# Layer 0's attention as a software pipeline, its output products moved to both ends of the first experts, and the single tiles spread

## Chip, cores and metric

The kernel runs on one core of a Trainium2 chip. The metric is the device time of one execution in microseconds (us), less is better. A core has a matrix engine (TensorE, PE in the rows), a vector engine (VectorE, DVE), an engine for activations (ScalarE, ACT), a general one (GpSimd, POOL) and one that issues transfers (SyncE, SP). Each runs its own list of instructions in order, and they wait for each other by semaphores. Tiles lie in on-chip memory; the results of TensorE go to eight banks called PS, 128 x 512 numbers each.

## What is computed

All numbers are float32. Two layers, each an attention-like mixer times the silu of a mixture of experts, added to x:

```python
x = L0_attn_x                                  # 32 x 256 tokens of D = 128
xn = _layernorm(x, axis=-1)
s = _L0_attn_ref(xn, ...)                      # linear attention, below
g = _silu(_L0_ffn_ref(xn, ...))                # top-1 of 8 experts, F = 512, relu
x = x + s * g
xn = _layernorm(x, axis=-1)
s = _L1_attn_ref(xn, ...)                      # a recurrence in chunks of 32
g = _silu(_L1_ffn_ref(xn, ...))                # top-2 of 8 experts, F = 512, gelu
x = x + s * g

def _L0_attn_ref(x, Wq, Wk, Wv, Wo):           # 16 heads of 8
    Q, K, V = x @ Wq, x @ Wk, x @ Wv
    Qf, Kf = elu(Q) + 1, elu(K) + 1            # = min(exp(.), 1) + max(., 0)
    Kv = einsum('bhlm,bhln->bhmn', Kf, V)      # sums over the 256 tokens
    K1 = sum(Kf, axis=tokens)
    out = (Qf Kv) / (Qf K1 + 1e-6)             # per head
    return out @ Wo
```

## The kernel before

The 64 tiles of 128 tokens are taken in 16 **groups** of four (G = 16, GT = 4), and in eight **pairs** of groups. The stages follow each other; a barrier of all engines stands behind the attention and another behind the merge.

**Attention of layer 0** (0 to 165 us). For each group TensorE transposes the normed tokens (`turn`, L560, four groups ahead), multiplies them with the weights of K and V (`project`, four products of 256 columns, L598) and of Q (L600, one bank), forms the sums over tokens (`sums`, L610), applies them to the queries (`apply`, L619), transposes the divided result (`turn_back`, L627), multiplies it with Wo (`final`, L633), and forms the gate's logits (`logits`, L575, in odd groups with `ranks`, L567 and L568). ScalarE takes the exponentials and copies V (`exps`, L919 to L921), copies the transposed tiles (`keep_turned`, L900), the transposed result (`keep_out`, L926) and the product with Wo into S (`keep_s`, L930), norms tokens (`normalize`, L894), and in groups 3 and 7 takes square roots (`root`, L888), for which it loads another table. VectorE masks the sums (`mask`, L1462), makes the features of keys and queries (`phi`, L1449 to L1456), divides (`divide`, L1469 to L1473), and does the routing: `choose`, `count` and `slots` (L1259 to L1264, the row numbers at which a pair's tokens go to their experts). GpSimd sends each tile's rows to a buffer in HBM sorted by expert (L499); its sends of a pair wait for that pair's `slots`.

TensorE's list for group g is project(g+1), sums(g), turn_back(g-1), turn(g+4), apply(g), final(g-1), logits(g+4).

**Experts** (165 to 314 us in layer 0, 677 to 947 in layer 1). Tiles of 256 rows (whole: 31 in layer 0, 63 in layer 1) and of 128 rows (singles: nine in each layer, the odd half blocks of the eight experts) are worked on in turn, all whole tiles first, then the singles. TensorE turns the rows of tile t+2 (L687), multiplies tile t+1 with the first weights (hidden, L697) and tile t with the second (result, L709). VectorE writes the destinations of the rows (`DST`, L1614, L1617) and adds bias and result; GpSimd stores by an indirect transfer to ybuf (L445). SP loads rows and both weights of each tile, 256 KB each, in a ring of four. The results lie in a ring of two, so the result of t waits for the store of t-2, and the destinations of t for that of t-4:

```python
if not (isinstance(t, int) and t < WB):
    v.wait_ge((f.y_out0, f.y_out1)[q % 2], stored_at(la, t, q, use, WB))
```

**Merge** (314 to 380 us). In eight pairs the sorted results are fetched back; VectorE multiplies them with S (`gate`, L1299), adds x (L1303) and takes norm statistics (L1309 and small steps); ScalarE roots, norms (`apply`, L864) and copies (`keep`, L872); TensorE transposes (L528) and forms the next gate's logits (L537). Then follow the recurrence (to 676 us), layer 1's experts and the combination (to 995).

## Time and profile before

| | us |
|---|---|
| median of three runs (lowest, highest) | 996.84 (994.31, 998.26) |
| the profiled execution | 997.4 |
| its span, from the first instruction to the last | 995.1 |
| mean granted clock of TensorE | 0.916 of full speed |
| attention of layer 0, until the barrier lets go | 165.3 |
| experts of layer 0, to their last result | 314.2 |
| merge, to 380 | 65.8 |
| recurrence, to 677.4 | 297.4 |
| experts of layer 1, to 947 | 269.6 |
| combination | 48.1 |

The granted clock is a share of 2.4 GHz: 1.00 is the upper level, 0.50 is 1.2 GHz, and a mean between them says that a stretch had both. Busy shares are means over a stretch; which engine ends a wait is read from the timelines, where the brackets behind a row give the idle time before it and what ended it.

### The profile page before, as it was taken

The numbers are of one execution on the slowest core, as the hardware profiler recorded it, in microseconds if no ns is written. First come the engines' busy times: TensorE is split into PE (matmuls) and PEld (weight loads), VectorE is DVE, ScalarE is ACT, GpSimd is POOL, SyncE is SP. The second block draws the span as 40 slices with busy tenths as digits, with TensorE's granted clock in tenths as the row PEclk, the third lists the DMA queues.
The fourth block names the chain that finished last, engine by engine and source line by source line (L and its number), as shares of the span: only waits on it lengthen the run. The fifth ranks groups of instructions, "written<-read, shape, count | busy, mean of one in ns | idle before, by whom it ended". The sixth has DMA issues, their size and how long they took to land.

```text
span 995.1 us, 20613 instructions
## 1 busy us (share of the span) xinstructions
PE 850.0 (85%) x5482; PEld 770.1 (77%) x5482; DVE 677.8 (68%) x1859; ACT 486.8 (49%) x1117; POOL 513.1 (52%) x503
## 2 busy tenths in 40 slices
PE   5998995999995497879999999998999999999700
PEld 4778884899984496768888888887899999999700
DVE  7677784655553978898999999995444444444456
ACT  6477642767764572124444444434344443434356
POOL 2336462455552001477888888771455454545435
PEclk9899997999998556889999999998999999999965
DMA  6931015677775201011111111044677777777678
GB/s 176 387 129 42 25 57 147 190 202 215 211 205 165 109 1 42 22 46 43 50 44 54 43 56 45 30 125 126 193 209 208 212 206 207 210 210 195 193 229 285
DMA packets 152225, 137.97 MB, mean 139 GB/s; under 512 B 14254, under 2 KB 124812, under 8 KB 150892
## 3 DMA queue, kind: packets, MB, share of 16 engines
q1 hardware_dynamic: 139436, 111.05, 38.7%
q0 software_dynamic: 12736, 26.31, 7.7%
q8 instruction: 22, 0.36, 0.2%
q14 instruction: 31, 0.25, 0.1%
HBM read 90.92 MB, written 42.19 MB: 134 GB/s over the span
## 4 chain that ended last, share of the span: by engine, by line
PE 52%; DVE 19%; issue 10%; DMA 7%; ACT 6%; POOL 3%; SPq 2%; DVEq 1%; POOLq 1%; ACTq 0%; PEldq 0%
PE PS L697 15%; PE PS L709 15%; PE PS L759 5%; PE PS L780 4%; DVE ARENA L1765 3%; DMA ybuf<-ARENA,DST 3%; DMA ARENA<-ybuf 2%; PE PS L598 2%; POOL disp L499 2%; DVE XN L1806 2%; PE PS L781 2%; ACT XN_ROWS L864 2%; PE PS L687 2%; DVE B L1781 2%; PE PS L537 1%
## 5 line engine op out<-in xcount | busy, mean ns | idle before, releaser
L445 POOL DMA_INDIRECT ybuf<-ARENA,DST x206 | 197.8, 960 | 238.8 <-DVE ARENA L1681 126.7
L1001 ACT ACTIVATE ARENA<-PS,ARENA 128x256 f32<-128x256 f32 (+1 forms) x448 | 167.6, 456 | 167.5 <-PE PS L697 135.0
L697 PE MATMUL PS<-ARENA,XN 128*128 128x256 f32 (+1 forms) x896 | 204.3, 372 | 12.8 <-issue 7.4
L709 PEld LDWEIGHTS PS<-XN,ARENA 128*128 128x128 f32 x1648 | 200.8, 193 | 5.7 <-ACT ARENA L1001 1.1
L709 PE MATMUL PS<-XN,ARENA 128*128 128x128 f32 x1648 | 203.2, 276 | 0.7 <-ACT ARENA L1001 0.7
L697 PEld LDWEIGHTS PS<-ARENA,XN 128*128 128x128 f32 x896 | 156.2, 194 | 34.6 <-issue 13.4
L780 PE MATMUL PS<-XN,TOEP 128*128 128x256 f32 x512 | 153.6, 382 | 1.5 <-POOL XN L2027 1.5
L2036 POOL DMA_INDIRECT disp<-XN_ROWS,POS x128 | 128.5, 1004 | 38.4 <-issue 38.4
L2027 POOL TENSOR_TENSOR XN<-ARENA 128x1024 f32<-128x1024 f32 x48 | 92.2, 1949 | 94.7 <-ACT ARENA L1075 94.1
L781 PEld LDWEIGHTS PS<-XN,TOEP 128*128 128x128 f32 x512 | 97.6, 191 | 13.0
L499 POOL DMA_INDIRECT disp<-XN_ROWS,POS x64 | 63.6, 993 | 82.3 <-DVE POS L1264 60.7
L781 PE MATMUL PS<-XN,TOEP 128*128 128x128 f32 x512 | 98.4, 274 | 0.0
L780 PEld LDWEIGHTS PS<-XN,TOEP 128*128 128x128 f32 x512 | 78.1, 193 | 3.3 <-POOL XN L2027 2.4
L1639 DVE COPY ARENA<-COLS 128x4 f32 x112 | 24.6, 219 | 63.0 <-issue 58.8
L759 PE MATMUL PS<-WT,ARENA 128*128 128x128 f32 x384 | 52.4, 299 | 16.7 <-DVE ARENA L1765 16.7
L759 PEld LDWEIGHTS PS<-WT,ARENA 128*128 128x128 f32 x384 | 49.7, 212 | 20.5 <-DVE ARENA L1765 13.5
L1075 ACT ACTIVATE ARENA<-PS 128x512 f32<-128x512 f32 x48 | 25.4, 598 | 73.5 <-PE PS L759 73.5
L687 PE MATMUL PS<-IDENT,ARENA 128*128 128x128 f32 x206 | 42.5, 283 | 10.7 <-ACT ARENA L991 8.4
L1781 DVE TENSOR_TENSOR ARENA<-PS,ARENA 128x1024 f32<-128x1024 f32 x32 | 39.0, 1220 | 13.1 <-PE PS L781 13.1
L1681 DVE TENSOR_TENSOR ARENA<-PS,ARENA 128x256 f32<-128x256 f32 (+1 forms) x72 | 29.2, 406 | 26.7 <-PE PS L709 26.3
L1765 DVE SCALAR_TENSOR_TENSOR ARENA<-ARENA,COLS 128x512 f32<-128x512 f32 x64 | 43.9, 747 | 1.4
L1787 DVE TENSOR_REDUCE ARENA<-B 128x128 f32<-128x1024 f32 x32 | 38.9, 1214 | 0.6
(277 smaller groups left out, 1382.6 us busy)
## 6 DMA issues: line engine op xcount, KB each, us to landing
XN<-in_L_ffn_w SPq DMA_DIRECT2D x144, 256.0 KB
XN<-in_L_ffn_W SPq DMA_DIRECT2D x80, 256.0 KB
ARENA<-disp SPq DMA_DIRECT2D x94, 130.0 KB, 2.3
disp<-XN SPq DMA_DIRECT2D x10, 1040.0 KB, 15.9
ARENA<-ybuf SPq DMA_DIRECT2D x32, 256.0 KB, 4.5
X<-in_L_attn_x SPq DMA_DIRECT2D x16, 256.0 KB, 4.5
ARENA<-ybuf SPq DMA_DIRECT2D x8, 512.0 KB, 5.3
ARENA<-XN_ROWS SPq DMA_DIRECT2D x16, 256.0 KB, 2.6
```

Source lines behind the costliest of these rows:

```text
L445: pool.indirect_dma_start(out=ybuf, out_offset=bass.IndirectOffsetOnAxis(ap=DST[:, q, h:h + 1], axis=0), in_=F_Y[q % 2][:, h, :], in_offse ...
L499: pool.indirect_dma_start(out=disp[0], out_offset=bass.IndirectOffsetOnAxis(ap=POS[:, 0, tile:tile + 1], axis=0), in_=XN_ROWS[:, tile, :], ...
L687: last = pe.transpose(PS[:, par, h * P:(h + 1) * P], rows[:, h, :], IDENT[:])
L697: last = pe.matmul(PS[:, 2 + 2 * par + c // 2, (c % 2) * SLOT:(c % 2) * SLOT + n], F_W1[q][:, c * P:(c + 1) * P], F_X[par][:, 0:n], start= ...
L709: last = pe.matmul(PS[:, 6 + par, h * D:(h + 1) * D], F_H[par][:, c, h * P:(h + 1) * P], F_W2[q][:, c, :], start=(c == 0), stop=(c == FC - 1))
L759: last = pe.matmul(PS[:, 1 + i, j * D:(j + 1) * D], R_MIX[:, i, j * P:(j + 1) * P], WT[:, i, :], start=True, stop=True)
L780: pe.matmul(pv, TOEP[:, 4 * c + h, 0:P], kv, start=True, stop=False)
L781: last = pe.matmul(pv[:, 1::2, :], TOEP[:, 4 * c + h, P:2 * P], kv[:, 0::2, :], start=False, stop=True)
L1001: last = nc.scalar.activation(F_H[par][:, c, 0:n], PS[:, 2 + 2 * par + c // 2, (c % 2) * SLOT:(c % 2) * SLOT + n], func, bias=F_PAR[par][: ...
L1765: last = v.scalar_tensor_tensor(out=R_MIX[:, i, :].rearrange("p (s t) -> p s t", s=2), in0=R_XX.rearrange("p (s t) -> p s t", s=2), scalar ...
L2027: pool.tensor_tensor(KV[par].rearrange("p (a m n) -> p a m n", n=HN, m=HN)[:, of_heads, :, :], k.unsqueeze(2).to_broadcast([P, HEADS, HN, ...
L2036: pool.indirect_dma_start(out=disp[1], out_offset=bass.IndirectOffsetOnAxis(ap=POS[:, i, tile:tile + 1], axis=0), in_=XN_ROWS[:, tile, :], ...
```

## The change

1. **Attention.** turn_back and final leave the loop; `divide` writes its result, not yet multiplied with Wo, into S. TensorE's list for group g becomes sums(g), turn(g+4), project(g+1), apply(g), logits(g+4). The projection of Q writes to two banks in turn (1 and 7) and has a semaphore of its own. ScalarE loses keep_out and keep_s and gains a Relu of K, so that VectorE makes the features of the keys from two tiles in on-chip memory, in one step at the end of its list for the group before. `divide` of group g-1 stands at the head of VectorE's list for g.
2. **Output products.** For each pair eight transposes, a copy on ScalarE, eight products with Wo, and a copy on VectorE back into S (`ahead`). Pairs 0 and 1 stand behind the attention loop, ahead of the barrier; pairs 2 to 7 behind the experts of layer 0, where VectorE has the copies of pairs 2 to 5 ahead of its first gate, and those of 6 and 7 ahead of the second and third.
3. **Singles.** They stand at tiles 7, 11, ... 39 of layer 0 and 7, 15, ... 71 of layer 1. The loops unroll eight tiles instead of four.
4. **Results.** A ring of four results and of eight destinations. A result waits for the store of t-4; destinations wait for none.
5. **First loads.** SP issues the first weights of four tiles before it waits for the sent rows, then four loads of rows.

TensorE's list for one group in the middle of the attention (PS are the result banks, ARENA the work tiles, WA the weights), before:

```order
L598 MATMUL PS<-WA,ARENA 128x256 x4
L600 MATMUL PS<-ARENA,WA 128x512
L610 MATMUL PS<-ARENA 128x144 x4
L627 MATMUL PS<-IDENT,ARENA 128x128 x4
L560 MATMUL PS<-IDENT,XN_ROWS 128x128 x4
L619 MATMUL PS<-ARENA 128x144 x4
L633 MATMUL PS<-WA,ARENA 128x128 x4
L575 MATMUL PS<-COLS,ARENA 128x8 x4
```

and after:

```order
L685 MATMUL PS<-ARENA 128x144 x4
L633 MATMUL PS<-IDENT,XN_ROWS 128x128 x4
L670 MATMUL PS<-WA,ARENA 128x256 x4
L675 MATMUL PS<-ARENA,WA 128x512
L695 MATMUL PS<-ARENA 128x144 x4
L648 MATMUL PS<-COLS,ARENA 128x8 x4
```

Sums (L685) now stand first; the next group's projections of K and V (L670) and Q (L675) behind the transposes (L633); L627 and L633 of before are gone.

VectorE's list at the start of the merge (L1679 and L1757 are the last results of the experts, L1299 and L1371 the gate), before:

```order
L1679 TENSOR_TENSOR ARENA<-PS,ARENA 128x128 x2
L1299 TENSOR_TENSOR ARENA<-ARENA,S 128x1024
L1303 TENSOR_TENSOR X<-ARENA,X 128x1024
L1309 BN_STATS ARENA<-X 128x6 x8
L1147 TENSOR_TENSOR ARENA<-ARENA 128x8
```

and after:

```order
L1757 TENSOR_TENSOR ARENA<-PS,ARENA 128x128
L1361 COPY S<-PS 128x1024 x4
L1371 TENSOR_TENSOR ARENA<-ARENA,S 128x1024
L1375 TENSOR_TENSOR X<-ARENA,X 128x1024
L1381 BN_STATS ARENA<-X 128x6 x8
```

Four copies of 128x1024 (L1361) stand between the last result and the first gate; one more stands ahead of the second gate, and one ahead of the third.

TensorE's list around singles in layer 0 (turn, hidden, result; a single's hidden products have 128 columns, and its result four products). Before, at the end of the stage:

```order
L687 MATMUL PS<-IDENT,ARENA 128x128
L697 MATMUL PS<-ARENA,XN 128x128 x4
L709 MATMUL PS<-XN,ARENA 128x128 x8
L687 MATMUL PS<-IDENT,ARENA 128x128
L697 MATMUL PS<-ARENA,XN 128x128 x4
L709 MATMUL PS<-XN,ARENA 128x128 x4
```

and after, at the first single:

```order
L745 MATMUL PS<-IDENT,ARENA 128x128 x2
L755 MATMUL PS<-ARENA,XN 128x128 x4
L767 MATMUL PS<-XN,ARENA 128x128 x8
L745 MATMUL PS<-IDENT,ARENA 128x128 x2
L755 MATMUL PS<-ARENA,XN 128x256 x4
L767 MATMUL PS<-XN,ARENA 128x128 x4
L745 MATMUL PS<-IDENT,ARENA 128x128 x2
L755 MATMUL PS<-ARENA,XN 128x256 x4
L767 MATMUL PS<-XN,ARENA 128x128 x8
```

The single (hidden L755 with 128x128, result L767 x4) now has a whole tile's products on either side.

The diff, cut to its core:

```diff
+FIRST_SINGLE, PERIOD = 7, (4, 8)
+ROUND = 8
+OUT_EARLY = 2
+Q_BANKS = (1, 7)
...
+def single(la, t):
+    n = t - FIRST_SINGLE
+    return n // PERIOD[la] if n >= 0 and n % PERIOD[la] == 0 else None
...
-        F_Y = [t4(HALVES, D) for _ in range(2)]
+        F_Y = [t4(HALVES, D) for _ in range(WB)]
...
+        def pe_out(pe, first, end):
+            def turn_out(i):
+                pe.wait_ge(AT.out_made, 2 * i + 2)
+                pe.wait_ge(AT.ot_kept, i)
+                for j in range(PT):
+                    last = pe.transpose(PS[:, 2 + j // GT, j % GT * P:(j % GT + 1) * P], S[:, i * PT + j, :], IDENT[:])
+                last.then_inc(AT.o_turned, 1)
+            def out_weights(i):
+                pe.wait_ge(AT.ot_kept, i + 1)
+                if i >= 2:
+                    pe.wait_ge(s_ahead, i - 1)
+                for j in range(PT):
+                    last = pe.matmul(M_S[i % 2][:, j, :], M_OT[i % 2][:, j, :], WA[:, 3, :], start=True, stop=True)
+                last.then_inc(AT.s_made, 1)
+            turn_out(first)
+            for i in range(first, end):
+                if i + 1 < end:
+                    turn_out(i + 1)
...
+                out_weights(i)
...
             def project(g):
-                pe.wait_ge(AT.phi_made, g)
                 pe.wait_ge(AT.v_made, g)
...
+                last.then_inc(AT.kv_made, 1)
+                if g >= 2:
+                    pe.wait_ge(AT.phi_made, g - 1)
+                pe.matmul(PS[:, Q_BANKS[g % 2], :], WA[:, 0, :], xt.rearrange("p a b -> p (a b)"),
+                          start=True, stop=True).then_inc(AT.q_made, 1)
             def sums(g, par):
-                pe.wait_ge(AT.phi_made, g + 1)
+                pe.wait_ge(AT.phik_made, g + 1)
...
+        def ahead(v, i):
+            v.wait_ge(AT.s_made, i + 1)
+            v.tensor_copy(pair(S, i), M_S[i % 2]).then_inc(s_ahead, 1)
...
             def gate(i):
                 v.wait_ge(got[i % YB], 16 * (i // YB + 1))
+                v.wait_ge(s_ahead, i + 1)
...
+            for i in range(OUT_EARLY, PAIRS - 2):
+                ahead(v, i)
             for i in range(PAIRS + 1):
+                if i in (1, 2):
+                    ahead(v, PAIRS - 3 + i)
...
+            def keys(g, par):
+                act.wait_ge(AT.kv_made, g + 1)
+                act.wait_ge(AT.phik_made, g)
+                nc.scalar.activation(A_E, kv[:, :, 0, :], ACT.Exp)
+                nc.scalar.activation(A_R, kv[:, :, 0, :], ACT.Relu).then_inc(AT.rk_made, 1)
+                nc.scalar.activation(A_VA[par][:, :, 0:D], kv[:, :, 1, :], ACT.Copy).then_inc(AT.v_made, 1)
...
+            def phi_keys(g, par):
+                v.wait_ge(AT.rk_made, g + 1)
+                v.scalar_tensor_tensor(out=A_KF[par], in0=A_E, scalar=1.0, in1=A_R, op0=ALU.min, op1=ALU.add
+                                       ).then_inc(AT.phik_made, 1)
...
-                if not (isinstance(t, int) and t < WB):
-                    v.wait_ge((f.y_out0, f.y_out1)[q % 2], stored_at(la, t, q, use, WB))
...
-                if not (isinstance(t, int) and t < 2):
-                    v.wait_ge((f.y_out0, f.y_out1)[par], stored_at(la, t, q, use, 2))
+                if not (isinstance(t, int) and t < WB):
+                    v.wait_ge(y_out[q % WB], stored_at(la, t, q, use, WB))
...
+            for t in range(WB):
+                first_weights(sp, 0, t)
             for s in (D0.sent0, D0.sent1):
                 sp.wait_ge(s, 16 * GT * G // 2)
```

## Rows read from the trace of the kernel before

**Rows 1.** The page: busy time of each engine, its share of the span, instructions.

```profile
PE 850.0 (85%) x5482; PEld 770.1 (77%) x5482; DVE 677.8 (68%) x1859; ACT 486.8 (49%) x1117; POOL 513.1 (52%) x503
```

**Rows 2.** Stages: length; busy PE, PEld, DVE, ACT, POOL (instructions); clock; DMA share; GB/s.

```profile
36.11:130.27 94.16, 87.35 (x582) 77.82 (x581) 73.97 (x230) 64.65 (x150) 49.27 (x60) 0.96 0.30 115
...
180.00:286.80 106.80, 105.04 (x725) 98.67 (x726) 57.95 (x211) 73.09 (x194) 54.16 (x57) 1.00 0.73 206
286.80:314.20 27.40, 22.65 (x170) 20.86 (x169) 13.25 (x59) 15.27 (x54) 11.16 (x13) 0.94 0.63 181
314.20:332.60 18.40, 0.01 (x1) 0.00 (x0) 10.89 (x38) 5.02 (x12) 1.90 (x2) 0.54 0.60 236
332.60:380.00 47.40, 41.49 (x192) 40.53 (x192) 37.87 (x137) 30.31 (x71) 0.00 (x0) 0.50 0.00 1
690.00:920.00 230.00, 227.58 (x1568) 212.70 (x1567) 108.45 (x436) 94.59 (x242) 115.50 (x121) 1.00 0.75 206
920.00:947.00 27.00, 21.24 (x170) 19.11 (x167) 11.60 (x59) 11.48 (x37) 10.92 (x12) 1.00 0.65 182
```

**Rows 3.** Timeline of TensorE in one attention group; idle before in brackets.

```profile
110.41 0.60 PE L627 MATMUL PS<-IDENT,ARENA 128*128 128x128 f32 x4
110.85 0.60 PE L560 MATMUL PS<-IDENT,XN_ROWS 128*128 128x128 f32 x4
...
112.27 1.05 PE L633 MATMUL PS<-WA,ARENA 128*128 128x128 f32 x8
113.16 0.96 PE L575 MATMUL PS<-COLS,ARENA 128*128 128x8 f32 x8
```

**Rows 4.** Timelines of ScalarE and TensorE around a square root.

```profile
61.02 0.60 ACT L930 ACTIVATE S<-PS 128x512 f32<-128x512 f32 x1 [0.76 <-PE PS L633]
...
59.83 1.16 PE L633 MATMUL PS<-WA,ARENA 128*128 128x128 f32 x8 [1.68 <-ACT ARENA L926]
...
62.94 3.57 PE L598 MATMUL PS<-WA,ARENA 128*128 128x256 f32 x8
```

**Rows 5.** Timeline of VectorE: one of the two minimum steps of a group.

```profile
110.99 0.42 DVE L1449 TENSOR_SCALAR ARENA<-ARENA 128x512 f32<-128x512 f32 x1
```

**Rows 6.** Timeline of GpSimd, then the chain that ended last, end of the attention.

```profile
138.03 0.98 POOL L499 DMA_INDIRECT disp<-XN_ROWS,POS  x1 [4.36 <-DVE POS L1264]
...
157.60 2.31 DMA disp<-XN_ROWS,POS
159.99 5.31 POOLq L280
```

**Rows 7.** Timeline of TensorE: the first single of layer 0.

```profile
286.83 0.27 PE L687 MATMUL PS<-IDENT,ARENA 128*128 128x128 f32 x1
286.94 1.06 PE L697 MATMUL PS<-ARENA,XN 128*128 128x128 f32 x8
287.83 1.95 PE L709 MATMUL PS<-XN,ARENA 128*128 128x128 f32 x16
```

**Rows 8.** Timeline of TensorE: whole tiles and a single of layer 1.

```profile
687.11 1.89 PE L697 MATMUL PS<-ARENA,XN 128*128 128x256 f32 x8
...
690.84 1.89 PE L697 MATMUL PS<-ARENA,XN 128*128 128x256 f32 x8
...
916.44 1.89 PE L697 MATMUL PS<-ARENA,XN 128*128 128x256 f32 x8
...
928.52 1.13 PE L697 MATMUL PS<-ARENA,XN 128*128 128x128 f32 x8 [3.11 <-issue]
```

**Rows 9.** Timeline of VectorE at the start of the merge.

```profile
321.66 1.22 DVE L1299 TENSOR_TENSOR ARENA<-ARENA,S 128x1024 f32<-128x1024 f32 x1 [7.08 <-DMA ARENA<-ybuf]
...
326.79 1.22 DVE L1299 TENSOR_TENSOR ARENA<-ARENA,S 128x1024 f32<-128x1024 f32 x1
```

**Rows 10.** Timelines of ScalarE and TensorE in the merge.

```profile
337.58 1.00 ACT L872 ACTIVATE ARENA<-PS 128x1024 f32<-128x1024 f32 x1
...
332.62 1.97 PE L528 MATMUL PS<-IDENT,XN_ROWS 128*128 128x128 f32 x8 [18.41 <-ACT XN_ROWS L864]
```

More of the change, by code:

```diff
@@ L95, in all, with blocks @@
         return self.base + self.n
-def blocks(la, t):
-    return 1 if isinstance(t, int) and t >= WHOLE[la] else HALVES
+def single(la, t):
+    n = t - FIRST_SINGLE
+    return n // PERIOD[la] if n >= 0 and n % PERIOD[la] == 0 else None
+def blocks(la, t, q):
+    if isinstance(t, int):
+        return HALVES if single(la, t) is None else 1
+    return 1 if q % PERIOD[la] == PERIOD[la] - 1 else HALVES
 def stored(la, t):
-    return 16 * sum(blocks(la, u) for u in range(t % 2, t + 1, 2))
+    before = stored(0, TILES[0] - WB + t % WB) if la else 0
+    return before + 16 * sum(blocks(la, u, u % ROUND) for u in range(t % WB, t + 1, WB))
 def stored_at(la, t, q, use, back):
@@ L111, in stored_at, with near, of_singles, of_whole @@
         return stored(la, t - back)
-    return 16 * HALVES * (2 * use + q // 2 - back // 2 + 1)
+    like, n = q + 2 * ROUND, ROUND
+    each = (stored(la, like + n - back) - stored(la, like - back)) * WB // n
+    return use * each + stored(la, like - back) - like // WB * each
+def near(la, t, q, use, by):
+    return t + by, (q + by) % ROUND, use + (q % WB + by) // WB
+def of_singles(table, la):
+    n = PERIOD[la]
+    first = FIRST_SINGLE + 1 - n
+    return table[:, first:first + n * SINGLES].rearrange("p (a b) -> p a b", b=n)[:, :, n - 1]
+def of_whole(table, numbers, la):
+    n = PERIOD[la]
+    first = FIRST_SINGLE + 1 - n
+    pieces = [(table[:, 0:first], numbers[:, 0:first])] if first else []
+    return pieces + [(table[:, first:first + n * SINGLES].rearrange("p (a b) -> p a b", b=n)[:, :, 0:n - 1],
+                      numbers[:, first:first + (n - 1) * SINGLES].rearrange("p (a b) -> p a b", b=n - 1))]
 def program(nc, a, out):
@@ L713, in body @@
             def body(t, q, use):
-                turn(t + 1, (q + 1) % WB, use + (q + 1) // WB)
+                turn(*near(la, t, q, use, 1))
                 hidden(t, q, use)
-                result(t - 1, (q - 1) % WB, use + (q - 1) // WB)
+                result(*near(la, t, q, use, -1))
             if la:
@@ L971, in act_linear_attention @@
             normalize(3)
-            exps(0, 0)
+            keys(0, 0)
+            queries(0, 0)
             keep_turned(3)
@@ L1527, in dve_linear_attention @@
             count(0)
-            phi(0, 0)
+            phi_keys(0, 0)
             for g in range(G):
                 body(g)
+            for i in range(OUT_EARLY):
+                ahead(v, i)
             wv = WT[:, 1, :].rearrange("p (h m) -> p h m", m=HN)
@@ L1684, in body @@
             def body(t, q, use):
-                e = inputs(t + 1, (q + 1) % WB, use + (q + 1) // WB)
-                result(t - 1, (q - 1) % WB, use + (q - 1) // WB)
-                out_bias(e, t + 1, (q + 1) % WB)
-                if isinstance(t, int) and 1 <= t <= WB:
-                    (ends, rows_of, past, singles)[t - 1]()
+                e = inputs(*near(la, t, q, use, 1))
+                result(*near(la, t, q, use, -1))
+                out_bias(e, *near(la, t, q, use, 1)[0:2])
+                if not isinstance(t, int):
+                    return
+                if t == 1:
+                    ends()
+                    rows_of()
+                if t == 2:
+                    past()
+                if t == 3:
+                    singles()
             if la:
```

248 lines of the change are left out of this document (120 added, 128 removed).

## The prediction

> **What bounds the kernel now.** I read the page first, then the table of stages, then the timeline of each engine in the stages that the change touches. The page says that TensorE is busy 85% of the span, VectorE 68% and ScalarE 49% [rows 1]. That is a mean over unlike stages, and the table by stage splits it [rows 2]. In layer 0's attention, eleven groups from 36.11 to 130.27 took 94.16 us (8.56 each), with TensorE busy 87.35, VectorE 73.97 and ScalarE 64.65: TensorE leads, and the others are not far behind. Whole expert tiles run TensorE without a gap (105.04 of 106.80; 227.58 of 230.00). The nine singles at the end of each expert stage are different: TensorE is busy 22.65 of 27.40 and 21.24 of 27.00. Between layer 0's experts and the merge's first product, TensorE does nothing for 18.40 us, and its granted clock is 0.50 afterwards.
>
> The sum is made against the profiled execution, 997.4 us (a span of 995.1 and 2.3 around it), which lies 0.6 above the median of 996.84. I carry the difference over unchanged.
>
> **The attention groups.** In one group [rows 3] TensorE issues turn_back (L627, 110.41 to 110.85, 0.44) and final (L633, 112.27 to 113.16, 0.89); both leave the loop, 1.33 per group. TensorE's own work per group falls from 87.35/11 = 7.94 to 6.61. On ScalarE the copies L926 and L930 (0.60 each, as in [rows 4]) go and a Relu of the same 128x512 shape comes, so 64.65/11 = 5.88 falls to about 5.3. VectorE loses one of its 128x512 minimum steps (0.42 [rows 5]): 73.97/11 = 6.72 falls to 6.3. TensorE remains the largest at 6.61.
>
> The waits that are left: before, 94.16 - 87.35 = 6.8 us in eleven groups was idle, 0.62 each. The largest piece belongs to the groups with a square root, for which ScalarE loads another table and then the old one again: TensorE waited 1.68 for its copy [rows 4]. Those loads stay. The new order itself has slack: the projection of the next group now stands behind this group's sums, so while ScalarE and VectorE make the features of the keys (three steps of about 0.6), TensorE has the queries, apply and the logits, more than 2. But VectorE at 6.3 is now almost level with TensorE, so I add 0.2 of waits per group: 6.61 + 0.62 + 0.2 = 7.43, times 11 = 81.8, a gain of 12.4. Bounds: without any idle 6.61 x 11 = 72.7 (a gain of 21); if VectorE's and ScalarE's latencies set the pace, about 8.2 per group (a gain of 4).
>
> What ends the stage isn't TensorE but GpSimd. Its last sixteen row sends run without a pause from 138.03 to the last landing at 157.60 + 2.31 = 159.91, then 5.31 of queue drain until the barrier at 165.3 [rows 6]. They are released by the slot numbers of pair 6 (VectorE L1264), 7.8 after its group began at 130.27. In the new order that group begins with the sums instead of with the next projections (of 768 columns, some 2.6), and mask and queries come before the slots as before: I take 2.5 as gain. Ahead of the first group the new Relu adds 0.5. Together **-14** (from -6 to -19). Pairs 0 and 1 of the output products stand behind the loop on TensorE and VectorE, some 8 us, beside GpSimd's 27 us of sends and drain: they cost nothing, and would cost at most those 8 if the sends were not last.
>
> The new Relu on ScalarE: both its table loads and the other engine's work matter. The program's order has as many table loads after as before, so I cost it at one ACTIVATE of 0.6 only. The Trainium skill ("ScalarE: Activation LUTs", Rules for kernel authors) speaks against it: it wants relu on VectorE, not on ScalarE. By that rule the loop would pay some 0.5 per group on ScalarE for nothing, and if ScalarE were the bound the sum would end 11 x 0.5 = 5.5 higher, near 979 instead of 973. The rows say that ScalarE has the most free time of the three in this loop, and I go by them.
>
> **Start of layer 0's experts.** Weights of four tiles are now requested ahead of the wait for the rows, and no longer between them; in the chain [rows 6] the start stands behind GpSimd's drain, not behind weights. **-0.4** (0 to -2).
>
> **Whole tiles.** Destinations no longer wait for old stores, and a result waits for a store four tiles back. What of VectorE's waits for stores reaches TensorE is seen in its pace: hidden(2) to hidden(62) of layer 1 took 916.44 - 687.11 = 229.33, 3.82 per tile, where neighbours without a wait stand 690.84 - 687.11 = 3.73 apart [rows 8]. That is 60 x 0.09 = 5.5 us of waits in layer 1, and 31 x 0.09 = 2.8 in layer 0 if it is alike there. I take about half: **-1.5** and **-3** (0 to -2.8, 0 to -5.5).
>
> **Singles.** One single is a turn of 0.11, hidden products of 0.89 (from start to start [rows 7]) and as many result products, 1.89 of TensorE; nine are 17.0. At the end they take 27.4 [rows 2], of which 1.78 (twice 0.89) is the last whole tile's result: 25.6. There each single follows another and waits for VectorE and stores (one gap of 3.11 with no matmul [rows 8]). Between whole tiles a single's hidden products stand ahead of a whole tile's result (1.78), and its result behind a whole tile's hidden products (3.73 - 1.78 - 0.22 = 1.73), so its steps on ScalarE and VectorE are covered. Gain 25.6 - 17.0 = 8.6 less 1 for the tail, which stays: **-7.7** (0 to -8.6) in layer 0. In layer 1 27.0 likewise gives **-7.2** (0 to -8.2). DMA's share of 0.73 to 0.75 [rows 2] goes to about 0.82, since four tiles' weights come in 13.1 us instead of some 14.5.
>
> **The merge.** Call T the end of layer 0's experts (314.2). Before, the fetched rows arrive and the first gate starts at 321.66, T + 7.5 [rows 9]. Now VectorE must first copy the products of pairs 2 to 5, in order, before the first gate, and all later gates, norm steps and ScalarE's chain queue behind. Per pair TensorE needs eight transposes (0.88 by the turn's 0.11 each) and eight matmuls of 128 columns (1.78, as a whole tile's result), 2.66; ScalarE's copy is 1.00 [rows 10], VectorE's 1.22 by the gate of the same size [rows 9]. TensorE arrives from the experts at full clock and never stops. The first transposes and copies take 3; four products with three transposes between them 4 x 1.78 + 3 x 0.88 = 9.8; so the last matmul for pair 5 ends at T + 13, with waits between engines 13.5, its copy at T + 14.75. The first gate moves by +7.3. The copies of pairs 6 and 7 lie in the first pairs, where VectorE runs from gate to gate without idle (326.79 - 321.66 = 5.13): 2 x 1.22. **+9.7** (from +7 to +22). The recurrence and the combine are unchanged: 0.
>
> **Sum:** -14 - 0.4 - 1.5 - 7.7 + 9.7 - 3 - 7.2 = -24.1; 997.4 - 24.1 = 973.3, about **973** at the median.
>
> **Rivals.** First, the merge's products run at half clock. For it: the same kind of transposes and small matmuls run at 0.50 in 332.6 to 380 with TensorE mostly busy [rows 2], eight transposes taking 1.97 [rows 10]. Against: those come after 18 us of nothing. Price 4 x 2.66 more before the first gate and about 2 after: +12, time **985**.
>
> Second, the attention keeps its pace: it is a chain through ScalarE and VectorE that TensorE's work only fills. For it: VectorE is busy 73.97 and ScalarE 64.65 of 94.16, and neither loses as much as TensorE. Against: TensorE's 87.35 there leaves no room for a chain without it. A gain of 4 instead of 14: **983**.
>
> Third, the attention gains more: the idle 0.62 per group goes too, -20 or -21 instead of -14: **966**.
>
> Fourth, the singles give nothing, because what holds them is their own chain of loads, VectorE and stores, wherever they stand. For it: 3.11 with no matmul before one single [rows 8]. Against: the first single, behind a whole tile, has its products 0.11 behind its turn and the whole tile's result 0.89 behind those, with no pause [rows 7]. Then 15 of the gain is lost: **988**.
>
> Fifth, the other sign: the pauses in each attention group are spread such that the granted clock falls in every group, where it was 0.96. For it: behind the pause of 1.68 one projection took 3.57 for its eight products [rows 4], about twice what the full clock needs. With 60% of TensorE's 6.61 at half speed a group is 10.6, eleven are 116, +22 instead of -12: **1007**. It decides from 9.9 us per group upwards. The Trainium skill ("TensorE: Matmul & The Clock Gate", A second HAM failure mode: psum-queue depth-cycling) tells of just this, matmul groups with short idles that cycle banks and a clock that swings between its two levels. In [rows 2] the clock is 0.96 in groups that already cycle banks with short idles, so I give it little.
>
> **How the numbers follow.** Forecast 0.51; half clock in the merge 0.12; attention unchanged 0.14; attention better 0.08; singles nothing 0.06; clock in attention 0.05; the rest, several small losses that sum to no change, 0.04. The range of the forecast itself, from its terms' inner uncertainty, is 965 to 981. From 957 to 990 it reaches over the third, first, second and fourth rival, and leaves out the fifth and halves of the edges. A change of 0.5% is 5 us, about what a measurement of this kernel can tell from none. Faster by that: 0.87; the same: 0.07; slower: 0.06.
>
> **What would show it.** Starts of the key projections 7.2 to 7.6 apart in the middle of the attention (right), over 8 (second rival), over 9.9 at a lower clock (fifth). The barrier's end at about 151. No two singles in a row, and no gap above 1 us around them. The first gate about 14.75 behind the last expert result, with TensorE's clock 1.00 in between; with 0.50 there and 25 instead, the first rival. The prediction is wrong above all if the merge's copies on VectorE wait for something that I have not counted, since everything behind waits with them.

## The result and the profile after

The changed kernel takes 984.41 us at the median of four runs (983.04 to 987.33), the kernel before 997.55 beside it (994.31 to 999.01): a ratio of 0.9877, 95% interval 0.9842 to 0.9911. It is faster by 13 us, about half of the 24 forecast. That lies outside the 965 to 981 that the prediction gives for the forecast itself, and inside the 957 to 990 that reaches over its rivals. The profiled execution took 983.04 with a span of 981.3. The engines' busy times are almost those of [rows 1]; what changed is where they wait:

```profile
PE 847.0 (86%) x5482; PEld 768.0 (78%) x5482; DVE 678.2 (69%) x1853; ACT 483.8 (49%) x1109; POOL 514.9 (52%) x503
```

The stages that answer to [rows 2], with the same columns: eleven attention groups, the end of the attention, layer 0's experts, the output products behind them, the merge, layer 1's experts.

```profile
35.37:115.76 80.39, 72.80 (x445) 62.95 (x444) 66.66 (x199) 58.90 (x139) 47.71 (x58) 0.96 0.34 131
115.76:144.00 28.24, 20.77 (x99) 17.15 (x98) 21.49 (x59) 6.30 (x12) 18.34 (x20) 0.82 0.24 79
158.20:297.90 139.70, 137.13 (x955) 127.47 (x955) 74.10 (x299) 93.55 (x266) 65.69 (x68) 0.99 0.71 198
297.90:312.25 14.35, 13.11 (x117) 12.90 (x118) 4.82 (x5) 5.70 (x7) 2.92 (x4) 1.00 0.54 198
312.25:373.10 60.85, 44.76 (x222) 43.60 (x220) 50.86 (x177) 35.78 (x82) 0.00 (x0) 0.55 0.07 28
670.10:932.00 261.90, 258.98 (x1800) 241.68 (x1799) 122.38 (x523) 112.26 (x293) 126.31 (x132) 0.99 0.72 204
```

Eleven groups now take 80.39 instead of 94.16, at the same clock. To see where the rest went I cut each trace at the same six events: GpSimd's last row send of the attention, TensorE's first hidden products of layer 0, VectorE's last result of layer 0, the merge's first gate, the first hidden products of layer 1, the last result of layer 1. The first column is the time of the first event, the others are lengths in us, each the difference of two starts in a timeline; the experiments follow below.

| kernel | last send | to first hidden | experts 0 | to first gate | to layer 1 | experts 1 | rest |
|---|---|---|---|---|---|---|---|
| before | 157.6 | 10.4 | 146.3 | 7.4 | 355.7 | 269.6 | 48.1 |
| after | 142.9 | 15.3 | 139.4 | 14.7 | 357.9 | 261.9 | 49.2 |
| forecast, after - before | -14 | -0.4 | -9.2 | +7.3 | +2.4 | -10.2 | 0 |
| measured, after - before | -14.7 | +4.9 | -6.9 | +7.3 | +2.2 | -7.7 | +1.2 |
| e1_rows_first | 142.6 | 12.5 | 141.3 | 14.7 | 357.1 | 261.5 | 49.6 |
| e2_singles_last | 144.2 | 15.6 | 146.0 | 14.7 | 358.6 | 263.0 | 47.2 |
| e3_out4 | 142.7 | 17.8 | 142.1 | 9.3 | 358.9 | 261.8 | 49.3 |
| e4_toep_later | 139.8 | 15.3 | 141.5 | 14.7 | 357.7 | 261.2 | 50.5 |
| e5_table_later | 146.0 | 15.4 | 143.3 | 14.7 | 357.2 | 264.0 | 49.8 |
| e6_stores | 144.5 | 15.5 | 152.6 | 17.5 | 357.1 | 275.4 | 49.1 |
| e7_relu_dve | 144.0 | 15.8 | 139.3 | 14.7 | 358.8 | 259.7 | 49.9 |
| e8_one_bank | 148.8 | 12.9 | 140.4 | 14.7 | 357.8 | 260.1 | 50.0 |
| e9_interleave | 142.9 | 17.1 | 140.5 | 9.5 | 359.1 | 261.3 | 49.4 |
| e10_light_singles | 144.2 | 15.0 | 142.1 | 14.7 | 358.9 | 261.0 | 48.8 |
| e11_table_first | 143.2 | 20.9 | 139.2 | 14.7 | 357.6 | 261.9 | 50.8 |
| e12_all | 139.6 | 11.4 | 142.0 | 9.4 | 358.7 | 261.3 | 48.3 |

How far one profile can be trusted is seen in the column itself: kernels with the same attention send last between 142.6 and 146.0, and those with the same expert code take 139.3 to 142.1 in layer 0 and 259.7 to 261.9 in layer 1. Less than two or three us in these stages says nothing. The ways to the first hidden products and to the first gate are steadier: where nothing was changed on them they agree within 0.8 and 0.1, but for e8_one_bank and two runs at a lower clock told of at the end.

The attention and the merge came out near the forecast. Three places did not: the way from the last send to the first hidden products, and both stages of experts. The first is read in SyncE's own timeline of the changed kernel (L431 and L436 ask for the two weights of a tile, L458 for its rows) and ScalarE's first instruction on them:

```profile
145.75 0.37 SPq L431 DMA_DIRECT2D XN<-in_L_ffn_W  x1
146.32 0.40 SPq L436 DMA_DIRECT2D XN<-in_L_ffn_W  x1
...
151.38 0.38 SPq L436 DMA_DIRECT2D XN<-in_L_ffn_W  x1
152.61 0.39 SPq L458 DMA_DIRECT2D ARENA<-disp  x1
...
156.08 1.28 ACT L1054 ACTIVATE ARENA<-ARENA 128x128 f32<-128x128 f32 x4 [8.26 <-DMA ARENA<-disp]
```

The rows had been sent by 142.92 + 2.5 = 145.4. SyncE asked for them 7.2 later, behind eight weight transfers at 1.7 us per tile, and ScalarE stood idle for 8.26 until they came. Before, the first rows were asked for ahead of the first weights, and the start waited for GpSimd's drain [rows 6].

Nor could SyncE ask for the weights any earlier. Its list first waits for the table of tiles (their experts and rows), which VectorE makes at the end of the routing. Its last step, in the kernel before (L1289) and after (L1354):

```profile
157.65 0.18 DVE L1289 CAST TR<-TEF 128x31 int32<-128x31 f32 x1
...
144.60 0.25 DVE L1354 CAST TR<-TEF 128x4 int32<-128x4 f32 x2
```

Before, the table was finished at 157.83 and the last rows landed at 159.91, 2.1 apart; after, at 144.85 and 145.4. Four tiles' weights at 1.7 never fitted between them.

### The profile page after: what moved, and what is told of

It is laid out like the page before. It is cut to its first block, busy times and chain, and to the rows that moved or that the text cites. A ratio compares the mean times of both kernels' runs of the same rounds, so it can differ in the third digit from the quotient of the medians.

```text
span 981.3 us, 20392 instructions
## 1 busy us (share of the span) xinstructions
PE 847.0 (86%) x5482; PEld 768.0 (78%) x5482; DVE 678.2 (69%) x1853; ACT 483.8 (49%) x1109; POOL 514.9 (52%) x503
## 4 chain that ended last, share of the span: by engine, by line
PE 49%; DVE 22%; issue 10%; ACT 6%; POOL 4%; DMA 4%; SPq 4%; DVEq 2%; POOLq 0%; ACTq 0%; PEldq 0%
PE PS L755 16%; PE PS L767 15%; PE PS L817 5%; DVE ARENA L1850 3%; PE PS L838 3%; PE PS L745 2%; ACT XN_ROWS L932 2%; POOL disp L2118 2%; DVE XN L1891 2%; DMA ARENA<-ybuf 1%; PE PS L839 1%; POOL XN L2109 1%; DVE B L1866 1%; DMA ARENA<-disp 1%; PE PS L670 1%
## 5 line engine op out<-in xcount | busy, mean ns | idle before, releaser
L1064 ACT ACTIVATE ARENA<-PS,ARENA 128x256 f32<-128x256 f32 x448 | 167.2, 455 | 156.1 <-PE PS L755 120.8
L755 PE MATMUL PS<-ARENA,XN 128*128 128x256 f32 (+1 forms) x896 | 203.2, 370 | 4.3 <-issue 2.2
L767 PEld LDWEIGHTS PS<-XN,ARENA 128*128 128x128 f32 x1648 | 199.8, 192 | 4.8
L767 PE MATMUL PS<-XN,ARENA 128*128 128x128 f32 x1648 | 201.8, 275 | 0.0
L755 PEld LDWEIGHTS PS<-ARENA,XN 128*128 128x128 f32 x896 | 155.1, 193 | 25.3 <-issue 4.2
L1717 DVE COPY ARENA<-COLS 128x4 f32 x112 | 21.9, 196 | 60.9 <-issue 57.5
L1759 DVE TENSOR_TENSOR ARENA<-PS,ARENA 128x256 f32<-128x256 f32 x72 | 29.3, 407 | 49.9 <-PE PS L767 49.2
L745 PE MATMUL PS<-IDENT,ARENA 128*128 128x128 f32 x206 | 42.1, 280 | 7.2 <-ACT ARENA L1054 6.7
L1054 ACT ACTIVATE ARENA<-ARENA 128x128 f32<-128x128 f32 x71 | 25.0, 394 | 33.1 <-DMA ARENA<-disp 32.8
```

The source lines that it names most:

```text
L745: last = pe.transpose(PS[:, par, h * P:(h + 1) * P], rows[:, h, :], IDENT[:])
L755: last = pe.matmul(PS[:, 2 + 2 * par + c // 2, (c % 2) * SLOT:(c % 2) * SLOT + n], F_W1[q][:, c * P:(c + 1) * P], F_X[par][:, 0:n], start= ...
L767: last = pe.matmul(PS[:, 6 + par, h * D:(h + 1) * D], F_H[par][:, c, h * P:(h + 1) * P], F_W2[q][:, c, :], start=(c == 0), stop=(c == FC - 1))
L1064: last = nc.scalar.activation(F_H[par][:, c, 0:n], PS[:, 2 + 2 * par + c // 2, (c % 2) * SLOT:(c % 2) * SLOT + n], func, bias=F_PAR[par][: ...
```

## The experiments

All are the changed kernel with one edit, unless said otherwise. Ratios are to the kernel before, run on the same chip; their intervals are 0.002 to 0.005 to either side. By the ratio alone only e2_singles_last, e5_table_later and e6_stores are slower than the change (0.9877), and only e12_all is faster; the smaller effects are read from the table of stages.

**e1_rows_first.**

```diff
-            for t in range(WB):
-                first_weights(sp, 0, t)
+            first_weights(sp, 0, 0)
             for s in (D0.sent0, D0.sent1):
                 sp.wait_ge(s, 16 * GT * G // 2)
             for t in range(WB):
                 load_rows(sp, 0, t, t)
+            for t in range(1, WB):
+                first_weights(sp, 0, t)
```

> SyncE asks for the weights of tile 0, then waits for the sent rows, then loads the rows of four tiles, then the other weights. Theory (SyncE's eight weight transfers in front of the first rows are what the start of layer 0's experts waits for): the first rows are asked for at about 147 instead of 152.6, the first hidden product starts at 152 to 153 instead of 158.2, and all that follows moves by as much: 978 us. Rival (GpSimd's queue drain of some 5 us behind the last send holds the barrier anyway, or the later weights hold tiles 1 to 3): the first hidden product moves by less than 2, or hidden(1) to hidden(3) give it back: 982 to 984.

Ratio 0.9862 (0.9822 to 0.9902), 981.4. The first hidden products came 12.5 behind the last send instead of 15.3. So SyncE's order cost 2.8, between the two forecasts; hidden(0) to hidden(6) take as long as in the changed kernel (24.6 and 24.4), so the later weights of tiles 1 to 3 don't give it back. What held the rest is in the chain that ended last:

```profile
146.96 3.60 PE PS L578 x32
150.56 0.02 issue
150.59 1.22 DVE S L1361
151.81 0.20 DVE WVM L1615
152.04 0.29 DVE WT L1617
152.33 0.05 DVEq L320
...
152.55 0.07 ACT ARENA L1054
```

It is not GpSimd's drain. The early output products (L578) and VectorE's copies of them (L1361) arrive last at the barrier, at 152.4; sends and drain end at 142.59 + 2.5 + 5.3 = 150.4. The products of pairs 0 and 1, which I had at nothing, cost 2 us as soon as SyncE no longer hides them.

**e2_singles_last** and **e10_light_singles.** In the first the nine singles stand at the end (`single` returns t - WHOLE[la]). The second adds to it:

```diff
-                e = sp.value_load(TE[0:1, bass.ds(t, 1)], min_val=0, max_val=E - 1)
+                e = 0 if blocks(la, t, q) == 1 else sp.value_load(TE[0:1, bass.ds(t, 1)], ...)
```

> All nine singles of each layer stand at the end again; the ring of four results and all else stay as after the change. Theory (around each spread single VectorE's chain of one tile, about 3.1 us, is longer than TensorE's 2.85, so spreading brings 0.5 per single and layer less than I forecast): layer 0's experts end 4 to 5 us later, layer 1's 3 to 4 later, 991 to 993 us. Rival one (my forecast's size): 7.7 and 7.2 later, 998. Rival two (spreading gives nothing, the ring of four gave what was gained): within 2 us of the changed kernel, 984.

> Beside the kernel with all singles at the end (e2_singles_last): the singles' weights are those of expert 0, so that SyncE doesn't read the expert's number for them; rows, transfers and all other work are the same in size. The output of the singles' rows is that of another expert. Theory (at the end singles go at SyncE's own pace, 2.9 us for one tile's two numbers and three transfers, with one number less about 2.1): the singles of layer 0 come 2.3 to 2.5 apart instead of 2.85, now at VectorE's pace, some 4 us less than e2_singles_last; in layer 1, where they came 2.5 apart, 1 to 2 less. Rival (VectorE's chain or the weights' transfer sets the 2.85): no change against e2_singles_last.

e2_singles_last: ratio 0.9939 (0.9920 to 0.9959), 989.66. Against it the spread singles save 4 to 6.6 in layer 0's experts and 1 to 3 in layer 1's, and lose 1.8 in the rest, where GpSimd now has a whole tile's two stores ahead of the last one: the first fetch behind layer 1's experts is asked for 5.15 behind the last result, with the singles at the end 3.39. The forecast of 7.7 and 7.2 was far too large in layer 1.

In exchange the rings gave more there (e2_singles_last also keeps the loops of eight tiles and the new place of the singles' table, which it doesn't separate from them): with the singles where they always were, layer 1's experts take 263.0 instead of 269.6, layer 0's 146.0 instead of 146.3. Most of it is in the whole tiles. TensorE's hidden(2) and hidden(62) of layer 1 in e2_singles_last (L748):

```profile
688.80 1.89 PE L748 MATMUL PS<-ARENA,XN 128*128 128x256 f32 x8
...
913.27 1.89 PE L748 MATMUL PS<-ARENA,XN 128*128 128x256 f32 x8
```

They are 224.47 apart, 3.74 per tile, where it was 229.33 and 3.82 before [rows 8]: 4.9 less. The rest of the 6.6 lies at the singles behind them.

e10_light_singles: ratio 0.9907 (0.9877 to 0.9936), 985.70; layer 0 3.9 less than e2_singles_last (3.2 of it at the singles), layer 1 2.1 less, as the theory said. SyncE's requests for the rows of singles (L451) in e2_singles_last:

```profile
290.90 0.33 SPq L451 DMA_DIRECT2D ARENA<-disp  x1
...
293.90 0.33 SPq L451 DMA_DIRECT2D ARENA<-disp  x1
...
296.90 0.33 SPq L451 DMA_DIRECT2D ARENA<-disp  x1
```

and in e10_light_singles, which reads one number less per single:

```profile
284.03 0.34 SPq L451 DMA_DIRECT2D ARENA<-disp  x1
...
286.34 0.34 SPq L451 DMA_DIRECT2D ARENA<-disp  x1
```

They come 3.00 apart in the one and 2.31 in the other; over the last five requests the mean is 3.06 and 2.65. SyncE's list for one tile takes about 3.0, whole or single; a row of singles at the end of layer 0 goes at that pace, not at VectorE's. (In e10_light_singles all nine also read the same weights; whether that makes their transfers shorter is not shown.) The step on singles, which names VectorE and stores, was wrong on this, and rival four, which names loads beside VectorE and stores, named the cause as one of three.

What a spread single still loses is seen around one of them (t = 15) in the changed kernel, TensorE first (L745 turn, L755 hidden, L767 result):

```profile
213.19 1.06 PE L755 MATMUL PS<-ARENA,XN 128*128 128x128 f32 x8
...
215.87 0.38 PE L745 MATMUL PS<-IDENT,ARENA 128*128 128x128 f32 x2
216.36 1.99 PE L755 MATMUL PS<-ARENA,XN 128*128 128x256 f32 x8
218.19 1.05 PE L767 MATMUL PS<-XN,ARENA 128*128 128x128 f32 x8
219.34 0.44 PE L745 MATMUL PS<-IDENT,ARENA 128*128 128x128 f32 x2
219.62 1.89 PE L755 MATMUL PS<-ARENA,XN 128*128 128x256 f32 x8
```

and VectorE's last step ahead of the hidden products at 216.36, then ScalarE's ahead of the turn at 219.34:

```profile
215.76 0.54 DVE L1726 TENSOR_SCALAR ARENA<-PS,ARENA 128x256 f32<-128x256 f32 x1
```

```profile
218.59 0.69 ACT L1054 ACTIVATE ARENA<-ARENA 128x128 f32<-128x128 f32 x2 [1.50 <-DMA ARENA<-disp]
```

A turn of two takes 0.22, so TensorE was free at 216.09 and at 219.08; it waited 0.27 for VectorE and 0.26 for rows that SyncE had asked for late, 0.5 at this single. Four tiles take (280.85 - 186.35)/7 = 13.5 from single to single in layer 0, where 13.1 would be without waits (3 x 3.73 + 1.89); eight tiles of layer 1 take (899.91 - 699.50)/7 = 28.6, where it would be 28.0. So a spread single loses 0.4 to 0.6.

**e5_table_later** and **e11_table_first.** The first restores the order of before, one of the four steps of the singles' table behind each of tiles 1 to 4; the second makes the whole table ahead of tile 0.

```diff
-                if t == 1:
-                    ends()
-                    rows_of()
-                if t == 2:
-                    past()
-                if t == 3:
-                    singles()
+                if 1 <= t <= 4:
+                    (ends, rows_of, past, singles)[t - 1]()
```

> The four steps of the table of singles stand behind tiles 1, 2, 3 and 4, one each, as before the change, instead of two behind tile 1. Theory (the pauses of 1.19 and 0.49 before hidden(3) and hidden(4) of layer 0 come from the two steps together): the pause before hidden(3) falls below 0.4, 1 to 1.5 us gained in layer 0 and up to 1 in layer 1, 982 to 983 us. Rival (the pauses come from late rows or weights): both stay, 984.

> In layer 0 the table of the singles is made in one piece ahead of the first tile, while VectorE waits for the first rows; layer 1 as in the changed kernel. Theory (the pauses before hidden(3) and hidden(4), and SyncE's wait for the table before it may load tile 7, come from the table's place behind tiles 1 to 3): both pauses go, SyncE asks for tile 7's rows about 3 us earlier than at 178.4, layer 0's experts take 2 to 3 us less: 981 to 982. Rival (VectorE has no free time there, the first tile starts later by the table's 5 us): 984 to 988.

e5_table_later: ratio 0.9937 (0.9915 to 0.9958), 989.89, slower than the change. The pause before hidden(3), in the changed kernel

```profile
170.73 1.96 PE L755 MATMUL PS<-ARENA,XN 128*128 128x256 f32 x8 [1.19 <-issue]
...
175.19 1.97 PE L755 MATMUL PS<-ARENA,XN 128*128 128x256 f32 x8 [0.49 <-issue]
```

did fall, to 0.36, so the table makes it. But SyncE may not load tile 7, the first single, before the table is done, and everything behind it in its list waits too: its request for tile 7's rows moved from 20.2 behind the first hidden product (178.43) to 22.9 (184.30), and TensorE then waited 1.76 for these rows at 186.57. Beside the changed kernel the two stages of experts took 3.9 and 2.1 longer; neither theory nor rival had that. Another 3.1 of the profiled run is its later last send, which is chance, since the attention is the same. e11_table_first: ratio 0.9886 (0.9849 to 0.9923), 984.05; the pauses went, and the table's 3.9 us stood in front of the first tile instead. (Of the 20.9 to the first hidden products some 2 more come from early output products at the lower clock, as in e9_interleave below.) VectorE has no free time there, since its own copies of early output products end only at the barrier. Nothing was gained, as the rival said: 1.7 us of pauses are the price of the early place, which I had not costed.

**e6_stores.** The waits of before, with the new rings and places:

```diff
                 v.wait_ge(rows_in[q], 16 * (LOADS_BEFORE[la][q] + use + 1))
+                if not (isinstance(t, int) and t < WB):
+                    v.wait_ge(y_out[q % WB], stored_at(la, t, q, use, WB))
...
-                if not (isinstance(t, int) and t < WB):
-                    v.wait_ge(y_out[q % WB], stored_at(la, t, q, use, WB))
+                if not (isinstance(t, int) and t < 2):
+                    v.wait_ge(y_out[(q - 2) % WB], stored_at(la, t, q, use, 2))
```

> The waits for stores as before the change: destinations wait for the store of four tiles back, a result for that of two back; the rings stay larger, the singles spread. Theory (in layer 1 the waits for stores held whole tiles to 3.82 instead of 3.73, and more around singles; in layer 0 hardly): layer 1's experts take 5 to 7 us longer than the 261.5 of the changed kernel, layer 0's at most 2 longer than 139 to 141.5: 989 to 992. Rival (spread singles leave the stores enough time, so that the larger ring is worth nothing beside them): within 2 us, 984 to 986.

Ratio 1.0183 (1.0135 to 1.0230), 1015.66: 31 us more than the change, and slower than the kernel before. Both stages of experts took 13 us longer, twice what the theory said for layer 1 and far above its 2 for layer 0, and the first gate came 2.8 later behind the last result. VectorE's destinations near a single (L1694):

```profile
210.06 0.17 DVE L1694 CAST DST<-ARENA 128x2 uint32<-128x2 f32 x1 [1.36 <-DMA ybuf<-ARENA,DST]
...
213.53 0.17 DVE L1694 CAST DST<-ARENA 128x2 uint32<-128x2 f32 x1 [0.90 <-DMA ybuf<-ARENA,DST]
```

VectorE's waits for stores, summed over the whole run (us, times, longest), at the destinations of layer 1 and layer 0, before (L1617, L1614) and in e6_stores (L1697, L1694):

```profile
DVE ARENA L1617 <- DMA ybuf<-ARENA,DST: 25.1, 33, 2.8
DVE DST L1614 <- DMA ybuf<-ARENA,DST: 10.7, 20, 1.8
...
DVE ARENA L1697 <- DMA ybuf<-ARENA,DST: 21.1, 27, 1.9
DVE DST L1694 <- DMA ybuf<-ARENA,DST: 17.1, 18, 1.7
```

The changed kernel has no such wait. So it is mostly the destinations that wait (35.8 before, 38.2 here); the results, which wait for the store of two back, came to 4.1 here. Against the kernel before, the rings with the singles at the end (e2_singles_last) change the two stages by -0.3 and -6.6, spread singles with the old waits by +6.2 and +5.8, and both together by -6.9 and -7.7. The rings are what lets the singles be spread. Why nearly the same sum of waits costs so much more with spread singles is not shown.

**e3_out4** and **e9_interleave**, on the merge: `OUT_EARLY = 4`, and VectorE's copies between the gates:

```diff
-            for i in range(OUT_EARLY, PAIRS - 2):
-                ahead(v, i)
             for i in range(PAIRS + 1):
-                if i in (1, 2):
-                    ahead(v, PAIRS - 3 + i)
+                for j in {0: (2, 3), 1: (4,), 2: (5,), 3: (6, 7)}.get(i, ()):
+                    ahead(v, j)
```

> The output products of pairs 0 to 3 stand behind the attention loop, those of 4 to 7 behind the experts (the change has 0 and 1 there). Theory (the merge's first gate waits for four products with their copies, 2.66 each on TensorE, and the early ones are hidden as long as the first rows come later than they end): the first gate comes 9.1 us behind the last result instead of 14.7; two more pairs ahead of the barrier end at about 157.6 instead of 152.3, where the rows arrive at 156: the experts start 1 to 2 later; gain 3.5 to 4.5, about 980. Rival (the early products are not hidden: they are the last arrival at the barrier): what the merge gains the barrier loses, 983 to 985.

> VectorE's copies of the output products are spread between the gates: pairs 2 and 3 ahead of the first gate, 4 ahead of the second, 5 ahead of the third, 6 and 7 ahead of the fourth. Theory (all that the merge lost is the wait of the first gate behind the copy of pair 5): the first gate comes 8 to 9 us behind the last result (the fetched rows allow 7.4) instead of 14.7; four copies of 1.2 then lie between gates instead of two, so the merge ends about 3.5 earlier, 981 us. Rival (ScalarE's chain of 5.6 per pair or TensorE at half clock takes it back, since the products now share time with the norm steps): within 1 us, 984.

Ratios 0.9871 (0.9823 to 0.9919) and 0.9868 (0.9828 to 0.9909). Both brought the first gate from 14.7 to about 9.4 behind the last result, near the theories, and gave part of it back: e3_out4 2.5 at the barrier, and e9_interleave 1.8 in the merge (from the first gate to the last logits 61.9 instead of 60.1); and 1.8 of e9's 17.1 to the first hidden products lies in early products at half clock (below). In the changed kernel the first gate stands right behind the copy for pair 5:

```profile
311.11 1.22 DVE L1361 COPY S<-PS 128x1024 f32<-128x1024 f32 x1 [1.44 <-PE PS L578]
312.25 1.22 DVE L1371 TENSOR_TENSOR ARENA<-ARENA,S 128x1024 f32<-128x1024 f32 x1
```

**e4_toep_later**, **e7_relu_dve**, **e8_one_bank**, on the attention:

```diff
-                if 8 <= g < 12:
-                    for h in range(4 * (g - 8), 4 * (g - 7)):
+                if 9 <= g < 13:
+                    for h in range(4 * (g - 9), 4 * (g - 8)):
                         v.wait_ge(toep_cut, h + 1)
```

```diff
-                nc.scalar.activation(A_E, kv[:, :, 0, :], ACT.Exp)
-                nc.scalar.activation(A_R, kv[:, :, 0, :], ACT.Relu).then_inc(AT.rk_made, 1)
+                nc.scalar.activation(A_E, kv[:, :, 0, :], ACT.Exp).then_inc(AT.rk_made, 1)
...
-                v.scalar_tensor_tensor(out=A_KF[par], in0=A_E, scalar=1.0, in1=A_R, op0=ALU.min, op1=ALU.add
+                v.tensor_scalar(A_E, A_E, 1.0, None, ALU.min).then_inc(AT.phik_steps, 1)
+                v.wait_ge(AT.phik_steps, g + 1)
+                v.wait_ge(AT.v_made, g + 1)
+                kv = PS[:, 2:4, :].rearrange("p b (j c d) -> p (b j) c d", c=2, d=D)
+                v.scalar_tensor_tensor(out=A_KF[par], in0=kv[:, :, 0, :], scalar=0.0, in1=A_E, op0=ALU.max, op1=ALU.add
                                        ).then_inc(AT.phik_made, 1)
```

```diff
-Q_BANKS = (1, 7)
+Q_BANKS = (1, 1)
...
-                if g >= 2:
-                    pe.wait_ge(AT.phi_made, g - 1)
+                if g >= 1:
+                    pe.wait_ge(AT.phi_made, g)
```

> VectorE's work on TOEP (two steps on each of four heads per group) stands in groups 9 to 12 instead of 8 to 11, one group behind GpSimd's cut of the same heads. Theory (in group 11 VectorE waits 3.2 us for a cut that stands in GpSimd's queue behind the row sends, and with it the slots of pair 6 and TensorE come late): the slots of pair 6 end near 119 instead of 122, GpSimd's last send and all behind it move by 2.5 to 3.3: 981 us. Rival (GpSimd's sends are the bound in this stretch, 5.1 us per group, and the wait is only VectorE's): the last send moves by less than 1: 984.

> ScalarE's Relu of the keys is taken out of the attention loop; VectorE takes the minimum of the exponentials, waits for ScalarE's copy of V (the same bank), and adds the maximum from the bank, two steps of 0.4 and 0.7 instead of one of 0.7. Theory (VectorE and TensorE are level in this loop, ScalarE has time to spare): VectorE's 0.4 lies in the chain from the projection of the keys to the sums and between the groups' steps, so GpSimd's last send comes 4 to 7 us later: 988 to 991. Rival (the Trainium skill's rule that relu belongs on VectorE; ScalarE is what the loop waits for): the last send comes 2 to 5 earlier, 980 to 982.

> The projection of the queries writes to one bank, and waits for VectorE's features of the queries of the group before. Theory (TensorE's transposes and key projection, 2.2 us, stand between the sums and the query projection, and VectorE's mask and features of the queries take 1.7 behind the sums, so the wait is nearly always over): the last send comes at most 2 us later: 984 to 986. Rival (the two banks carry the pipeline): eight or more later, 992.

e4_toep_later: ratio 0.9870 (0.9828 to 0.9911); the last send at 139.8, 3.1 earlier. In the changed kernel, now that groups are shorter, VectorE waits in group 11 for a cut that stands behind sends in GpSimd's list, and everything behind it with it:

```profile
117.75 0.63 DVE L1589 SCALAR_TENSOR_TENSOR TOEP<-IDENT,TU,TOEP 128x128 f32<-128x128 f32 x2 [3.21 <-POOL TOEP L550]
```

e7_relu_dve: ratio 0.9874 (0.9835 to 0.9912), the last send within the spread. Neither theory held: VectorE was busy 72.50 of the 81 us from 35 to 116 and still kept the pace. Relu's place makes no difference that can be seen here, for or against the Trainium skill's rule ("ScalarE: Activation LUTs", Rules for kernel authors). e8_one_bank: ratio 0.9870 (0.9831 to 0.9909); the last send at 148.8, 2.7 later than any with two banks and more than the 2 of the theory, but 2.4 is made up ahead of the first hidden products: VectorE's table of tiles, which lets SyncE ask for the weights, came 0.3 ahead of the last send's start and not 1.9 behind it. The second bank is worth 3 to 6 in the attention and nothing that the ratio shows.

**e12_all.** e1_rows_first, e4_toep_later and e9_interleave together.

> First rows ahead of the later weights, TOEP one group later, and the copies of the output products between the gates, all three in the changed kernel. Theory (the three lie in stages that follow each other, so their gains add: 2.8 + 2.5 to 3 + 3): 975 to 977 us. Rival (early output products are now the last arrival at the barrier, so that rows first gives nothing when GpSimd ends earlier): 979 to 980.

974.14 (972.43 to 975.45), ratio 0.9770 (0.9738 to 0.9802): 10 us less than the change, and the best kernel here. So the three gains add, as the theory said (8.3 to 8.8), as far as the intervals tell. Its start of the experts again hangs on GpSimd's drain, as before the change:

```profile
139.63 3.36 DMA disp<-XN_ROWS,POS
...
143.07 5.30 POOLq L320
...
148.86 0.39 ACT ARENA L1054
```

## Why the prediction was wrong

**Right.** The merge: first gate at T + 14.7 against 14.75, with a clock of 1.00, so the first rival fell; the copies of pairs 6 and 7 cost 2.3 between the first gate and the fourth (17.6 instead of 15.4), against 2.4. The attention's groups: TensorE's own work is 72.80/11 = 6.62 per group against 6.61, and the group 7.31 against 7.43. (That is a mean: single groups are 5.9 to 9.3 apart, not the 7.2 to 7.6 that was to show it.) The clock was 0.96 as before, so the fifth rival fell.

**Right in part by luck.** The last send came 14.7 earlier against 14, but not by the sum that stands there. Up to the group at 115.76 the gain is 14.5, where 12.4 less 0.5 was forecast. The 2.5 forecast behind it, for slots released earlier in their group, came out as 0.2 at the last send, because VectorE waited 3.2 for TOEP there, which the prediction had not seen; e4_toep_later gives 3.1 of it back.

**The step that failed** is "Start of layer 0's experts ... -0.4". It measured +4.9, 5.3 of the 10.3 us that the profiled run misses. I counted the transfers that no longer stand between the rows, and not the eight that the first rows are now queued behind on SyncE; nor that SyncE may not start them before VectorE's table of tiles, which was finished 2.1 ahead of the last rows in the kernel before and 0.6 ahead after. e1_rows_first shows 2.8 of it; the chain there gives 2 more to the early output products, which the prediction had at nothing because GpSimd was to end last. With the first queue mended and the attention's end moved (e12_all) the way from send to hidden products is 11.4.

**Singles and whole tiles** were mis-sized, and the singles for a wrong reason. Together -19.4 was forecast, and -14.6 came, -13.4 with the rest of the span. The singles at the end of layer 0 went at SyncE's pace of 3.0 per tile (e10_light_singles), which the step took for VectorE and stores; spread, each still loses 0.4 in layer 0 and 0.6 in layer 1, where the step said that all is covered, and the table and the last stores cost 1.7 and 1.8. So spreading brought some 1 to 3 in layer 1 and not 7.2. Whole tiles gained 4.9 in layer 1 where I took 3, near the bound of 5.5, and 0.4 in layer 0 where I took 1.5, with the table's pauses in it; e6_stores shows that this term and the singles' are not two terms that add. DMA's share, which was to rise to 0.82, stayed at 0.71 and 0.72.

What stays open: why old waits and spread singles together cost so much more than either, and what of 2 to 3 us between profiles of the same code is chance.

## What to carry to other kernels

When a transfer is moved ahead of a wait, count what is now queued behind it on the same issuing engine, at the price per request that its own timeline shows (here 1.7 us per tile's weights, 3.0 for a whole tile's requests), before calling the move free. An engine that only issues transfers can set the pace of small tiles: compare the distance of its requests with that of the tiles. And when one stage is shortened, look at each engine that was not its bound: here GpSimd's in-order sends and the products hidden beside them became the next waits.

## What was not expected

The last groups of the attention and the early output products run at either clock level, from one run to the next. In the changed kernel and in e9_interleave, whose code is the same up to there, eight transposes of the second early pair took in this order

```profile
145.70 1.06 PE L569 MATMUL PS<-IDENT,S 128*128 128x128 f32 x8 [1.20 <-ACT XN L917]
```

and

```profile
148.84 1.94 PE L569 MATMUL PS<-IDENT,S 128*128 128x128 f32 x8 [1.20 <-ACT XN L917]
```

after pauses of the same kind ahead of them; the granted clock was 1.00 there in the one and 0.50 in the other. Of the thirteen profiles with these products two, e9_interleave and e11_table_first, have them at the lower level. That alone moves the barrier by up to 4 us, and is part of the spread between profiles. The Trainium skill ("TensorE: Matmul & The Clock Gate", A second HAM failure mode: psum-queue depth-cycling) describes groups of matmuls with short idles between which the clock swings. Both levels are seen in this tail (a mean clock of 0.82 from 115.76 to 144 in the changed kernel, 1.00 from 115.73 to 147 in e12_all), and the lower one far less in the eleven groups ahead of it (0.96); that short idles are the cause is not shown here, since in the changed kernel TensorE had also stood idle for 2.84 in this tail, behind VectorE's wait for TOEP.
